# Four normalising products on Pool instead of VectorE, with new orders of work on every engine

## The edit

`norm_o` of units 0 to 3 is issued on Pool, that of units 4 to 7 stays on VectorE; whoever waits for the product waits for the semaphore of the engine that made it. All tables of places and the string of banks are new; the operations, their sizes and their number are those of before. Of the tables, only some entries are shown.

```diff
 PE_AT = {
...
-    "pv": dict(enumerate([600, 1102, 1300, 2000, 2200, 2500, 3500, 3700, 3900, 4300, 4800, 5100, 5400, 6000, 7000, 7000, 7000,
+    "pv": dict(enumerate([301, 1100, 1400, 2100, 2300, 2700, 3500, 3700, 3900, 4200, 4900, 5200, 5500, 5800, 7300, 7300, 7300,
         7900, 7900, 7901], 0)),
...
-    "out_project": dict(enumerate([1100, 2300, 4600, 6600, 7900, 7902, 7902, 7904], 0)),
+    "out_project": dict(enumerate([900, 3000, 4500, 6200, 7900, 7900, 7901, 7903], 0)),
...
 DVE_AT = {
...
-    "wf_columns": dict(enumerate([600], 0)),
+    "wf_columns": dict(enumerate([1700], 0)),
...
-    "turn_o": dict(enumerate([2600, 3800, 5900, 7000, 8500, 8700, 8704, 8705], 0)),
-    "invert_z": dict(enumerate([2700, 4200, 6300, 7700, 8501, 8701, 8704, 8705], 0)),
-    "norm_o": dict(enumerate([2800, 4400, 6700, 8100, 8700, 8703, 8704, 8705], 0)),
-    "turn_back": dict(enumerate([2801, 4500, 6800, 8500, 8702, 8704, 8704, 8706], 0)),
+    "turn_o": dict(enumerate([2300, 4700, 6000, 7101, 8300, 8702, 8703, 8704], 0)),
+    "invert_z": dict(enumerate([2400, 5200, 6100, 7600, 8300, 8702, 8703, 8704], 0)),
+    "norm_o": dict(enumerate([8500, 8702, 8703, 8704], 4)),
+    "turn_back": dict(enumerate([2700, 5400, 7100, 7700, 8701, 8702, 8703, 8704], 0)),
...
 POOL_AT = {
...
-    "zero_q": dict(enumerate([-998, -996, -994, -990], 0)),
-    "split_max": dict(enumerate([-988, -987, 500, 1100, 1500, 1901, 1902, 2301], 0)),
-    "ln2_rstd": dict(enumerate([700, 1101, 1901, 2301, 3101, 3103, 3103, 3105], 0)),
-    "ln2_apply": dict(enumerate([700, 1300, 2300], 0)),
-    "slack4": dict(enumerate([800, 2300, 2500, 3103, 3104, 3106, 3107, 3107], 0)),
-    "ln4_rstd": dict(enumerate([1100, 3100, 3102, 3103, 3105, 3106, 3107, 3107], 0)),
-    "finish_out": dict(enumerate([1900, 3101], 0)),
+    "zero_q": dict(enumerate([-998, -997, 300, 300], 0)),
+    "split_max": dict(enumerate([-993, 0, 400, 1100, 1502, 1901, 1903, 2200], 0)),
+    "norm_o": dict(enumerate([301, 1101, 1503, 1902], 0)),
+    "ln2_rstd": dict(enumerate([600, 1501, 1901, 2100, 3100, 3101, 3102, 3104], 0)),
+    "ln2_apply": dict(enumerate([700, 1502, 2300], 0)),
+    "slack4": dict(enumerate([1000, 1900, 3101, 3101, 3103, 3103, 3104, 3105], 0)),
+    "ln4_rstd": dict(enumerate([1100, 2700, 3102, 3104, 3104, 3104, 3105, 3105], 0)),
+    "finish_out": dict(enumerate([1500, 3100], 0)),
 }
 SP_AT = {
...
-    "stack_m": dict(enumerate([3, 4, 6, 7, 7, 7, 7, 7], 0)),
+    "stack_m": dict(enumerate([2, 3, 5, 6, 7, 7, 7, 7], 0)),
...
+        def wait_o_normed(engine, u):
+            if u in POOL_AT["norm_o"]:
+                engine.wait_ge(o_normed_pool, u + 1)
+            else:
+                engine.wait_ge(o_normed, u - min(DVE_AT["norm_o"]) + 1)
+
+        def norm_o(engine, u):
+            turned = o_turned_sb[:, u % KEEP, :].rearrange("p (h j x) -> p j h x", h=HG, j=HG)
+            rz_u = rz[:, u % KEEP, :].rearrange("p (h j) -> p j h", h=HG)
+            return engine.tensor_tensor(o_sb[:, u % KEEP, :].rearrange("p (j h d) -> p j h d", j=HG, h=HG),
+                                        turned[:, :, :, 0:DH], rz_u.unsqueeze(3).broadcast_to([P, HG, HG, DH]),
+                                        ALU.mult)
...
             def turn_back(u):
-                dve.wait_ge(o_normed, u + 1)
+                wait_o_normed(dve, u)
...
+            def norm_o_here(u):
+                pool.wait_ge(z_inverted, u + 1)
+                if u >= KEEP:
+                    pool.wait_ge(oT_ready, u - KEEP + 1)
+                norm_o(nc.gpsimd, u).then_inc(o_normed_pool, 1)
```

More of the change, by code:

```diff
@@ L9 @@
 PE_AT = {
-    "max_tile": dict(enumerate([-996, -996, -996, -995, -995, -995, -995, -995, -995, -993, -993, -992, -992, -992, -992, -992,
[5 rows of a table removed]
-    "pv": dict(enumerate([600, 1102, 1300, 2000, 2200, 2500, 3500, 3700, 3900, 4300, 4800, 5100, 5400, 6000, 7000, 7000, 7000,
-        7900, 7900, 7901], 0)),
[L18 to L21, removed]
@@ L22 @@
-    "wf_means": dict(enumerate([-996], 0)),
-    "out_project": dict(enumerate([1100, 2300, 4600, 6600, 7900, 7902, 7902, 7904], 0)),
-    "turn_x2": dict(enumerate([1300, 6600, 7501, 7901, 7903, 7904, 7905, 7906], 0)),
-    "ffn": dict(enumerate([1600, 7500, 7900, 7902, 7904, 7905, 7906, 7906], 0)),
+    "max_tile": dict(enumerate([-996, -996, -996, -996, -995, -995, -994, -994, -994, -994, -994, -992, -992, -992, 0, 0, 200, 200,
[5 rows of a table added]
+    "pv": dict(enumerate([301, 1100, 1400, 2100, 2300, 2700, 3500, 3700, 3900, 4200, 4900, 5200, 5500, 5800, 7300, 7300, 7300,
+        7900, 7900, 7901], 0)),
@@ new lines @@
+    "transpose_x": dict(enumerate([-1000, -999, -997, -995], 0)),
+    "project_kv": dict(enumerate([-1000, -998, -993, 300], 0)),
+    "project_q": dict(enumerate([-1000, -999, -996, -994], 0)),
+    "turn_v": dict(enumerate([-992, 300, 600, 800], 0)),
+    "wf_means": dict(enumerate([200], 0)),
+    "out_project": dict(enumerate([900, 3000, 4500, 6200, 7900, 7900, 7901, 7903], 0)),
+    "turn_x2": dict(enumerate([1700, 6200, 7900, 7902, 7902, 7904, 7905, 7906], 0)),
+    "ffn": dict(enumerate([1900, 6700, 7901, 7903, 7904, 7905, 7906, 7906], 0)),
@@ L26 @@
 }
 ACT_AT = {
-    "block_q": dict(enumerate([-994, -993, 1101, 2200, 3700, 4600], 0)),
-    "copy_xT": dict(enumerate([-1000, -998, -996, -995], 0)),
-    "high_k": dict(enumerate([-1000, -996, 500, 1000], 0)),
+    "block_q": dict(enumerate([-992, 201, 1101, 1800, 3700, 5500], 0)),
+    "copy_xT": dict(enumerate([-1000, -998, -995, -993], 0)),
+    "high_k": dict(enumerate([-1000, -996, -991, 901], 0)),
     "high_q": dict(enumerate([-999, -997, -994, -992], 0)),
-    "keep_v": dict(enumerate([-1000, -997, 301, 900], 0)),
@@ L33 @@
[L33 to L39, removed]
@@ L40 @@
-    "scale_f": dict(enumerate([2100, 7901], 0)),
+    "keep_v": dict(enumerate([-1000, -997, 200, 301], 0)),
+    "keep_q": dict(enumerate([-998, -995, -992], 1)),
+    "take_v": dict(enumerate([-991, 300, 600, 600], 0)),
+    "ln2_squares": dict(enumerate([900, 3000, 4500, 6200, 7900, 7902, 7903], 0)),
+    "ln2_scale": dict(enumerate([1100, 3500, 5100], 0)),
+    "ln3_squares": dict(enumerate([1200, 3900, 7800, 7900, 7902, 7905, 7905, 7908], 0)),
+    "copy_x2T": dict(enumerate([1700, 6200, 7901, 7904, 7904, 7906, 7907], 0)),
@@ L41 @@
+    "ln4_squares": dict(enumerate([1900, 7200, 7903, 7905, 7906, 7907, 7908], 0)),
+    "scale_f": dict(enumerate([2100, 7900], 0)),
 }
 DVE_AT = {
[L43 to L49, removed]
@@ L50 @@
-    "wf_rows": dict(enumerate([-994], 0)),
-    "wf_columns": dict(enumerate([600], 0)),
-    "block_causal": dict(enumerate([-1000], 0)),
-    "turn_m": dict(enumerate([700, 1300, 2801, 4401, 5901, 7701, 8400, 8700], 0)),
-    "turn_o": dict(enumerate([2600, 3800, 5900, 7000, 8500, 8700, 8704, 8705], 0)),
-    "invert_z": dict(enumerate([2700, 4200, 6300, 7700, 8501, 8701, 8704, 8705], 0)),
-    "norm_o": dict(enumerate([2800, 4400, 6700, 8100, 8700, 8703, 8704, 8705], 0)),
-    "turn_back": dict(enumerate([2801, 4500, 6800, 8500, 8702, 8704, 8704, 8706], 0)),
@@ L58 @@
[L58 to L62, removed]
+    "ln1_stats": dict(enumerate([-1000, -999, -998, -997], 0)),
+    "ln1_var": dict(enumerate([-1000, -999, -997, -994], 0)),
+    "ln1_apply": dict(enumerate([-1000, -998], 0)),
+    "low_k": dict(enumerate([-998], 0)),
@@ new lines @@
+    "low_q": dict(enumerate([-996], 0)),
+    "sum_wf": dict(enumerate([-997], 0)),
+    "wo_rows": dict(enumerate([-995], 0)),
+    "wf_rows": dict(enumerate([-996], 0)),
+    "wf_columns": dict(enumerate([1700], 0)),
+    "block_causal": dict(enumerate([-999], 0)),
+    "turn_m": dict(enumerate([500, 1600, 2800, 4500, 6001, 7600, 8301, 8702], 0)),
+    "turn_o": dict(enumerate([2300, 4700, 6000, 7101, 8300, 8702, 8703, 8704], 0)),
+    "invert_z": dict(enumerate([2400, 5200, 6100, 7600, 8300, 8702, 8703, 8704], 0)),
@@ L63 @@
+    "norm_o": dict(enumerate([8500, 8702, 8703, 8704], 4)),
+    "turn_back": dict(enumerate([2700, 5400, 7100, 7700, 8701, 8702, 8703, 8704], 0)),
+    "ln2_var": dict(enumerate([8705], 7)),
+    "ln2_apply": dict(enumerate([8700, 8703, 8704, 8704, 8706], 3)),
+    "copy_x2T": dict(enumerate([8707], 7)),
+    "ln4_var": dict(enumerate([8708], 7)),
+    "finish_last": dict(enumerate([8705, 8706, 8707, 8707, 8708, 8708], 2)),
 }
 POOL_AT = {
-    "ln1_rstd": dict(enumerate([-998, -996, -994, -991], 0)),
@@ L66 @@
[L66 to L69, removed]
-    "mask_causal": dict(enumerate([-999], 0)),
-    "ones_v": dict(enumerate([-997], 0)),
-    "ones_k": dict(enumerate([-1000, -989], 0)),
-    "zero_q": dict(enumerate([-998, -996, -994, -990], 0)),
-    "split_max": dict(enumerate([-988, -987, 500, 1100, 1500, 1901, 1902, 2301], 0)),
@@ L75 @@
-    "ln2_rstd": dict(enumerate([700, 1101, 1901, 2301, 3101, 3103, 3103, 3105], 0)),
-    "ln2_apply": dict(enumerate([700, 1300, 2300], 0)),
-    "slack4": dict(enumerate([800, 2300, 2500, 3103, 3104, 3106, 3107, 3107], 0)),
```

(51 more changed lines are left out.)

## The program it belongs to

```python
def attention(x, Wq, Wk, Wv, Wo):            # x: [16, 512, 256], 16 heads of 16, 4 key/value heads
    q = heads(x @ Wq.T); k = heads(x @ Wk.T); v = heads(x @ Wv.T)   # k, v repeated 4 times
    scores = einsum('bhqd,bhkd->bhqk', q, k) * 16 ** -0.5 + causal
    out = einsum('bhqk,bhkd->bhqd', softmax(scores), v)
    return out @ Wo.T

def ffn(x, weight, disha):
    return x @ weight.T + x.reshape(..., 4, 64).sum(-2) @ disha

x = x + layernorm(attention(layernorm(x)))
x = x + layernorm(ffn(layernorm(x)))
```

## Where the time went without the edit

| | before |
|---|---|
| time, 3 runs | median 106.33 us (106.29 to 114.34) |
| profiled execution | 106.09 us |
| its span, slowest core | 104.3 us (cores 100.2 to 104.3) |
| granted TensorE clock, mean | core 5: 0.945, core 1: 0.945, core 2: 1.000 |
| spans of these cores | 104.3, 104.3, 101.0 us |
| TensorE busy | 93.7 us, 90% |
| VectorE busy | 83.4 us, 80% |
| ScalarE busy | 75.3 us, 72% |
| Pool busy | 62.3 us, 60% |
| chain that ended last | PE 57%, POOL 12%, DVE 12%, issue 7%, DMA 4% |

### Its profile

How to read it: one execution, slowest core, us unless ns; L and a number is a source line. 1 busy time by engine, 2 the same in 40 slices (tenths; PEclk the granted TensorE clock), 3 DMA queues, 4 the chain that set the end, 5 groups by cost and what they waited for, 6 DMA issues and landing times.

```text
span 104.3 us, 2148 instructions; the slowest of 8 cores (100.2 to 104.3 us)
## 1 busy us (share of the span) xinstructions
PE 93.7 (90%) x539; PEld 51.8 (50%) x539; DVE 83.4 (80%) x355; ACT 75.3 (72%) x175; POOL 62.3 (60%) x134
## 2 busy tenths in 40 slices
PE   4959799987997999999999999999999999999730
PEld 1328568754543455345263534355555354588510
DVE  3575999999698596699999989999996093787661
ACT  3952453046975264699998998999999999878720
POOL 7669899930893280286409510750395396897770
PEclk9999999999995555999999999999999999999997
DMA  1997367332036450301000000000000010011122
GB/s 35 269 273 226 78 192 237 107 90 67 2 108 222 132 201 12 76 0 31 0 6 0 0 2 7 3 6 3 3 3 6 6 57 0 0 53 50 50 101 101
DMA packets 8508, 7.34 MB, mean 70 GB/s; under 512 B 1136, under 2 KB 8240, under 8 KB 8496
## 3 DMA queue, kind: packets, MB, share of 16 engines
q1 hardware_dynamic: 8208, 6.95, 22.4%
q10 hardware_dynamic: 288, 0.26, 0.8%
HBM read 2.10 MB, written 1.05 MB: 30 GB/s over the span
## 4 chain that ended last, share of the span: by engine, by line
PE 57%; POOL 12%; DVE 12%; issue 7%; DMA 4%; SPq 3%; ACT 1%; POOLq 1%; DVEq 0%
PE ps_bank L639 17%; PE ps_bank L623 15%; PE ps_bank L610 10%; POOL ln_rstd L1067 5%; PE ps_bank L650 5%; PE ps_bank L668 4%; DMA x_sb<-x 3%; DVE xhat L853 2%; POOL PT L1143 2%; DVE masked_scores L887 2%; PE ps_bank L557 2%; SPq L434 2%; PE ps_bank L578 2%; POOL ln_veps L1098 2%; DMA QS<-mT_sb 2%
## 5 line engine op out<-in xcount | busy, mean ns | idle before, releaser
L766 ACT ACTIVATE PT<-ps_bank 128x512 f32<-128x512 f32 x80 | 42.8, 656 | 4.1 <-PE ps_bank L623 3.9
L887 DVE CUSTOM_DVE_ANT_0 masked_scores<-ps_bank,causal_rows 128x288 bf16<-128x288 f32 (+13 forms) x96 | 40.4, 476 | 2.9 <-PE ps_bank L610 2.4
L1143 POOL TENSOR_SCALAR_AFFINE_SELECT PT<-PT 128x512 f32<-128x512 f32 x32 | 19.6, 640 | 8.8 <-ACT PT L766 8.5
L623 PE MATMUL ps_bank<-QS,KS 64*128 64x512 f32 x80 | 22.9, 471 | 1.0 <-DMA QS<-mT_sb 0.9
L610 PE MATMUL ps_bank<-KS,QP 64*128 64x288 f32 (+14 forms) x96 | 21.7, 375 | 0.7 <-ACT QP L757 0.7
L639 PE MATMUL ps_bank<-PT,V 128*32 128x512 f32 x160 | 21.6, 625 | 0.1
L610 PEld LDWEIGHTS ps_bank<-KS,QP 64*128 64x128 f32 x96 | 12.4, 196 | 10.4 <-ACT PT L766 5.4
L623 PEld LDWEIGHTS ps_bank<-QS,KS 64*128 64x128 f32 x80 | 11.5, 197 | 10.5 <-DVE m_raw L887 4.7
L1067 POOL TENSOR_TENSOR ln_rstd<-ln_veps,powexp 128x1 f32<-128x1 f32 (+1 forms) x20 | 12.4, 619 | 1.8 <-POOL ln_veps L1073 0.2
L911 DVE STREAM_TRANSPOSE o_turned_sb<-ps_bank 128x512 f32<-128x512 f32 x8 | 5.7, 716 | 6.8 <-PE ps_bank L639 6.8
L887 DVE DVE_READ_ACCUMULATOR2_ANT m_raw<- 128x1 f32 x128 | 10.5, 82 | 0.0
(11 more groups left out here) (83 smaller groups left out, 132.2 us busy)
## 6 DMA issues: line engine op xcount, KB each, us to landing
QS<-q_split SPq DMA_DIRECT2D x9, 256.0 KB, 2.6
block_out<-xhat SPq DMA_DIRECT2D x8, 128.0 KB, 1.7
x_sb<-x SPq DMA_DIRECT2D x7, 128.0 KB, 4.4
KS<-k_split SPq DMA_DIRECT2D x12, 64.0 KB, 2.0
QS<-q_split SPq DMA_DIRECT2D x6, 128.0 KB, 2.2
wout_sb<-wout SPq DMA_DIRECT2D x1, 512.0 KB, 5.8
QS<-mT_sb SPq DMA_DIRECT2D x32, 4.0 KB
wqkv_sb<-wqkv SPq DMA_DIRECT2D x1, 256.0 KB, 4.6
```

What stands on the lines that cost most here:

```text
L623: nc.tensor.matmul(bank("s", s)[:].rearrange("p (h q) -> p h q", h=HG), KS[row:row + TILE, b, i, P * kt:P * (kt + 1)], QS[row:row + TILE, ...
L766: nc.scalar.activation(PT[:, s % RING, :], bank("s", s)[:], ACT.Exp).then_inc(exp_done, 1)
L887: nc.vector.tensor_tensor_reduce(out=masked_scores[:, done % 3, 0:w], in0=bank("max", n)[:, at_column:at_column + w], in1=mask[:, S - w:S] ...
L1143: nc.gpsimd.affine_select(out=v, in_=v, compare_op=ALU.is_ge, fill=0.0, base=0, pattern=[[0, HG], [1, P]], channel_multiplier=-1).then_inc ...
```

## Expected

The prediction took matmuls on TensorE to bound the middle, VectorE the start and Pool the end. Gains of 0.4 us (start) and 0.7 us (tail), about 1.1 us off, gave 105.2 us, range 102.8 to 107.8.

## On the chip

Slower: a run takes 4.4% more time than it did.

The changed kernel is slower: 110.5 to 111.1 us, against 106.3 us before, a ratio of 1.044 (95% interval 1.037 to 1.051).

What follows compares the result with a forecast made beforehand.

Steps and rivals of the forecast that it cites:

- The start: Start, VectorE on the path: centring of the second weight's columns (0.68 us) moves behind the first blocked units, 0.4 us off.
- The move of the product: Middle, matmul-bound: four products leave VectorE (2.3 us) for half-free Pool (3 us); off the path.
- The clock: TensorE's granted clock: said to decide the rest; whether the new order avoids the half clock at 31 us left open.
- way to slower: The rival: late masks on Pool, TensorE runs dry, its clock falls for another 5 us; about 109 us.
- The rival: Unit 0's product on Pool, ahead of unit 1's masks, awaits VectorE's reciprocal: about 109 us; over 2% slower had chance 0.18.
- The tail: End, Pool on the path: unit 1's eps and power move ahead of the last mask, 0.2 us slack follows; 0.7 us less.

## Looking back

### Why the prediction was wrong

The forecast was 105.2 us, 1.1 us faster; the kernel came out at 110.7, 4.4 us slower. The step that failed is the sum of what changes on the path: it had a term for VectorE at the start and one for Pool in the tail, and put the moved zeroing at nothing, without a reason. It stands in the diff: two memsets on Pool, moved from before the first mask to behind the fourth.

- **Main cause, missed altogether.** The last two quarters of the zeroing of the second sequence's queries went behind unit 0's masks and ended at 33.0 us. SyncE issues in order, so the transfer of low queries that needs those zeros held its queue, and the maxima of unit 1, ready at about 29 us, stood behind it until 33.7. TensorE was idle for 4.7 us, on every core. With the memsets put back early, and nothing else, the kernel took 102.7 us instead of 110.7; with the memsets left late but the maxima moved ahead in SyncE's queue it took 103.2. The late zeroing alone, put into the kernel before, made that 7.6 us slower; part of this, by estimate some 2 us or more, is a stall on VectorE that the same edit brought.
- **The loss is twofold.** With the gap filled by matmuls on constants, and the wait as long as ever, the kernel took 108.2 us instead of 110.7. So at least 2.5 us are the half clock that follows the gap (on the profiled core the granted clock was 0.50 from 40 to 50 us, the lower of the two levels, 1.2 of 2.4 GHz; over all cores the stretch was 7 to 14 us long). On the median core the loss splits into 3.1 us of clock and 4.6 us of wait. By the Trainium skill ("TensorE: Matmul & The Clock Gate", Part 1: The HAM clock gate) the array is at the lower level by default and activity releases it. The traces agree in so far as every core fell behind the gap (mean clock 0.928 to 0.961), while six of eight stayed at 0.992 or more with the gap filled.
- **The start was counted as a gain of 0.4 us, since one operation of 0.68 us on VectorE moves behind unit 1.** The forecast took VectorE as what sets the start and saw that the wait for unit 1's maxima "has other causes too", but did not follow them into SyncE's table, where the answer was. A relief is seen: with the zeroing early the maxima of unit 0 went out at 22.7 us, 0.8 us earlier than before. Whether it comes from that operation is not shown, since all of VectorE's orders are new.
- **The move of the product was put at nothing, as off the path.** TensorE did stay full in the middle (29.6 of 30 us from 50 to 80 us, 29.9 before). Its price on Pool, 0.735 us, was that of an addition; it took 0.65 us, against 0.42 on VectorE in the same kernel.
- **The clock was left open.** The forecast could not tell whether the half clock would stay, and only its way to slower counted with "another 5 us" at the lower clock. The 4.7 us gap brought it to all cores, for 7 to 14 us. The kernel before varies with it too. All its cores waited 0.7 to 0.9 us for unit 1's maxima; behind that wait six of them fell to half clock and two stayed at full clock, in one execution. Its runs took 103.7 us with no core's mean clock under 0.975, and 105.2 to 107.2 when one was at 0.967 or below.
- **The rival had the right symptoms and the wrong culprit.** It said that Pool would wait for the reciprocal ahead of unit 1's masks, that TensorE would run dry and its clock fall, at 109 us. Its 109 us came near by luck. Pool did wait 5.0 us there, from 34.2 us on, when TensorE's gap had already begun. But with the product back on VectorE in the same orders, the gap was still 4.65 us and the kernel 111.6 us, 0.8 us slower, so that wait is not what cost the time. In the old orders the product on Pool alone gave 106.5 us against 105.2, with runs of 103.7 to 107.2 us in the kernel before, which settles no sign.
- **The tail was about right.** 0.7 us less was forecast, since eps and power of unit 1 leave the end of Pool's work. From the end of the last mask to the end of the span it is 13.9 us after and 14.9 us before (95.4 to 109.3, and 89.4 to 104.3), and 13.9 to 14.1 against 14.9 to 15.0 on the other cores.

### What to carry to other kernels

In a kernel of in-order queues with waits, each entry of a queue inherits the wait of every entry ahead of it, whether it needs it or not. When an order changes, take each moved producer, however small, find the first queue entry that waits for it, and ask what stands behind that entry; here 1.8 us of memsets, put where nothing seemed to wait for them, cost 8 us. An idle gap on TensorE is to be priced with the clock behind it, and a few matmuls on constants ahead of the wait show how much of the loss is clock.

### What was not expected of the hardware

In the kernel before with the zeroing late, two VectorE operations of 0.35 us each (256 f32 elements per partition, a subtraction of a scalar from SBUF to SBUF) took up to 1.69 us each, 2.93 us together, when Pool's 1.27 us product had started 0.1 us ahead of them and three more Pool operations followed without a break; the second of them ended at 18.98 us, just behind Pool's memset (18.83 us). In the kernel before they ran in 0.62 us, since Pool's product started only at 16.6 us, as they ended. All eight cores show the stall (1.24 to 1.51 us mean). By the Trainium skill ("SBUF — State Buffer", 🔬 SBUF: two separate sides) VectorE in a two-port mode and GpSimd share a pair of ports as an exclusive lock, and the loser blocks fully; the stall fits that, though no run here varied the mode. So here taking work from Pool slowed VectorE: the edit only moved two memsets away, and Pool's next operation started first. That the ports are the cause is not shown.

With the memsets put back early, the new orders and the product on Pool are faster than the kernel before: 102.7 us against a median of 106.7, and 1 us faster than that kernel's one run on the same chip with no core under 0.975. Most of the 4 us is the clock of the slowest core. Cores with a mean clock of 0.995 or more took 99.4 to 100.2 us (median 99.7), against 98.4 to 101.3 us (median 100.4) in the kernel before. So at equal clock the gain is about 0.7 us, against the 1.1 us that the forecast added up for all but the zeroing. In this kernel no core waits for unit 1's maxima, where all waited 0.7 to 0.9 us in the kernel before; that its clock stays up for that reason is not shown.
